# Eight PSUM banks instead of four in the gate and up matmuls of a BitNet feed-forward, and an attention pipeline that hands sixteen instead of eight probability steps to its tail

## The chip, the cores and the metric

The kernel runs on all 8 cores of one Trainium2 chip. Every core executes the same program on its own two sequences (2 x 2048 tokens of 16 x 2048) and exchanges nothing with the others. The metric is the device time in microseconds of the slowest core; lower is better.

## The reference, cut to what matters

One "macaron" layer: half a feed-forward, attention, half a feed-forward, each on a layer-normed input and added to the residual. Weights of the feed-forward are rounded to three levels, its activations to 8 bits. The attention rescales by the running denominator inside every step over 64 keys (`/ l_new` stands in the loop), so it isn't plain softmax: the kernel needs, per query and per block of 64 keys, a running maximum and a running sum.

```
def _flash_tiled(q, k, v, scale):
    ...
    def step(carry, kv):
        o, m, l = carry
        kj, vj = kv
        s = jnp.einsum('bhnqd,bhkd->bhnqk', qb, kj) * scale
        m_new = jnp.maximum(m, s.max(axis=-1))
        p = jnp.exp(s - m_new[..., None])
        alpha = jnp.exp(m - m_new)
        l_new = alpha * l + p.sum(axis=-1)
        o_new = (alpha[..., None] * o + jnp.einsum('bhnqk,bhkd->bhnqd', p, vj)) / l_new[..., None]
        return ((o_new, m_new, l_new), None)
...
def _L0_ffn_ref(x, w_gate, w_up, w_down):
    ...
    gate = jax.nn.silu(_bitlinear(x, w_gate))
    up = _bitlinear(x, w_up)
    return _bitlinear(gate * up, w_down)

x = x + 0.5 * _L0_ffn_ref(_layernorm(x, axis=-1), L0_ffn_w_gate, L0_ffn_w_up, L0_ffn_w_down)
x = x + _L0_attn_ref(_layernorm(x, axis=-1), L0_attn_Wq, L0_attn_Wk, L0_attn_Wv, L0_attn_Wo)
x = x + 0.5 * _L0_ffn_ref(_layernorm(x, axis=-1), L0_ffn_w_gate, L0_ffn_w_up, L0_ffn_w_down)
```

## The kernel before, in words

The program is written out by hand. Each engine has a list of instructions and waits, and `emit`, `wait` and `link` (a wait of an engine for its own last instruction) append to it, so the order in which the Python code calls them is the order on each engine. PSUM is eight banks of 128 x 512 float32. `mm_group` (line 179 on) puts a group of matmuls into one bank after TensorE has waited for that bank's last reader (`bev`), and `evac` reads a bank after its matmuls (`bmm`). Where a helper issues, the profile gives the line of the lambda it was handed.

Stages, in order of time: quantization of the three feed-forward weights (to about 1500 us), feed-forward 1 (to about 4500 us), attention for sequence 0 and for sequence 1 (to about 10900 us), feed-forward 2.

**Feed-forward** (`ffn_sublayer`). Eight tiles of 512 tokens. `stage1` normalizes and quantizes a tile; `evac_cb` drains the eight banks of the previous tile's down projection (line 572); `stage2` transposes the tile (line 600, banks 4 and 5), then walks 2 phases (gate, up) x 8 output chunks `oc` of 512 columns x 4 token chunks `tc`. Each of these is a group of 8 matmuls 128x512 (line 634) into one bank. In the gate phase ScalarE reads the bank with Silu (line 644), in the up phase VectorE reads it with a multiply (line 651). Before, an `oc` uses two banks: 0 and 1 or 2 and 3, `tc` 0 and 2 sharing one and `tc` 1 and 3 the other. The weights of an `oc` (1 MB) go to one of two buffers; SyncE waits for the last matmul of the `oc` that used it before (`wfree`, line 657). After the phases come the second quantization and its transposes (line 731) and the down projection (line 762).

**Attention** (`attn_heads`). 16 heads per sequence, pipelined in two passes.

- Pass A of head h: 64 steps (16 query chunks x 4 key chunks). A step is `passA_mm_max`: a score matmul (line 998, bank 0 or 1), a maximum per 64 keys on VectorE (line 1007), the maximum so far (line 1013), its negation on ScalarE (line 1019) and an exponential on ScalarE (line 1024); and one step later `passA_sum`, a sum per 64 keys on VectorE (line 1033).
- Then `smalls_augT`: the factors per query and block (lines 1047 to 1100 on VectorE, an Exp at 1051 and a Ln at 1071 on ScalarE) and 16 small transposes (line 1117). They give pass B its extra rows of the query operand.
- Pass B of head h: 64 steps `passB_sub`, a score matmul with these rows (line 1156, bank 2 or 3), then the product of the previous step's probabilities with V (`emit_pv`, line 1141, banks 4 to 7), and an exponential (line 1169) on ScalarE. It needs nothing of VectorE.

Pass B of head h-1 runs inside pass A of head h: `passA_loop` issues one `passB_sub` behind each A step while `i < 56`. The remaining eight (`passB_rest`, line 1207) are issued behind the loop, from `smalls_augT`, ahead of its own instructions; four copies of the output (line 1182, `passB_tail`) follow them. So on ScalarE the Exp of line 1051 stands behind the rest and the tail. This happens for 15 heads of each sequence, 30 in all. Head 0 of a sequence has pass A alone, and after head 15's pass A its own pass B runs alone (64 steps).

The new limits decide how many steps lie in the loop:

```
if hB is not None and i < 56:
    passB_sub(hB, i // 4, i % 4)
...
for j in range(56, 64):
    passB_sub(h, j // 4, j % 4)
```

Of the kernel before, what the change touches and what calls it, by code (L numbers as in the profile page):

```python
# [121 lines left out]
def build_program():  # L122
# [70 lines left out]
    def mm_group(matmuls, bank):  # L193
        b.wait("tensor", f"bev{bank}", bank_ev[bank])
        for m in matmuls[:-1]:
            b.emit("tensor", m)
        v = b.emit("tensor", matmuls[-1], tick=f"bmm{bank}")
        bank_mm[bank] = v
        return v

    def evac(eng, fn, bank):
        b.wait(eng, f"bmm{bank}", bank_mm[bank])
        v = b.emit(eng, fn, tick=f"bev{bank}")
        bank_ev[bank] = v
        return v
# [213 lines left out]
    def ffn_sublayer(Bf, x_src, x_dst, tag):  # L419
# [162 lines left out]
        def stage2(it, chain_v):  # L582
# [33 lines left out]
            for phase in range(2):  # L616
                wsrc = wg_q if phase == 0 else wu_q
                if phase == 1:
                    b.wait("vector", *silu_last)
                for oc in range(8):  # L620
                    wp = (phase * 8 + oc) % 2
                    if wfree[wp] is not None:
                        b.wait("sync", *wfree[wp])
                    wl = b.dma(wbuf[:, wp],
                               wsrc[:, oc * 512:(oc + 1) * 512].rearrange(
                                   "(c p) f -> p c f", p=128), f"{tag}wld{wp}")
                    b.wait("tensor", f"{tag}wld{wp}", wl)
                    if phase == 0 and oc == 0:
                        b.wait("tensor", *xq_ev[-1])
                        b.wait("tensor", *xq_ev[-2])  # L630
                    for tc in range(TC):
                        bk = ((phase * 8 + oc) % 2) * 2 + (tc % 2)
                        mms = [
                            (lambda E, ic=ic, tc=tc, wp=wp, bk=bk: E.matmul(  # L634
                                ps[bk][:],
                                xq_fm[:, ic, tc * 128:(tc + 1) * 128],
                                wbuf[:, wp, ic], start=(ic == 0),
                                stop=(ic == 7)))
                            for ic in range(8)]
                        mm_group(mms, bk)  # L640
                        if phase == 0:
                            evac("scalar",
                                 lambda E, tc=tc, oc=oc, bk=bk, d=dqg:
                                 E.activation(
                                     gu[:, tc, oc * 512:(oc + 1) * 512],
                                     ps[bk][:], AF.Silu,
                                     scale=d[:, tc:tc + 1]), bk)
                        else:
                            evac("vector",
                                 lambda E, tc=tc, oc=oc, bk=bk, d=dqu:  # L650
                                 E.scalar_tensor_tensor(  # L651
                                     gu[:, tc, oc * 512:(oc + 1) * 512],
                                     ps[bk][:], d[:, tc:tc + 1],
                                     gu[:, tc, oc * 512:(oc + 1) * 512],
                                     ALU.mult, ALU.mult), bk)
                    bklast = ((phase * 8 + oc) % 2) * 2 + 1
                    wfree[wp] = (f"bmm{bklast}", bank_mm[bklast])
                    if phase == 0:
                        silu_last = (f"bev{bklast}", bank_ev[bklast])
                    else:  # L660
                        up_last = (f"bev{bklast}", bank_ev[bklast])
# [26 lines left out]
            for tc in range(TC):  # L688
# [36 lines left out]
                for g in range(8):  # L725
                    tb = 4 + (g % 2)
                    b.wait("tensor", f"bev{tb}", bank_ev[tb])
                    for j in range(4):
                        oc = g * 4 + j
# [7 lines left out]
                              lambda E, tc=tc, g=g, tb=tb: E.tensor_copy(  # L737
                                  hq_fm[:, g * 4:(g + 1) * 4,
                                        tc * 128:(tc + 1) * 128],
                                  ps[tb][:, 0:512].rearrange(  # L740
                                      "p (a t) -> p a t", a=4)), tb)
# [8 lines left out]
            for oc in range(32):  # L750
# [6 lines left out]
                for dc in range(2):  # L757
                    for tc in range(TC):
                        bk = dc * 4 + tc
                        b.emit("tensor",  # L760
                               lambda E, oc=oc, dc=dc, tc=tc, wp=wp, bk=bk:
# [196 lines left out]
    def attn_heads(Ba, Bh, sq, tag, vdone):  # L958
# [71 lines left out]
        def passA_sum(qc, kq, ev):  # L1030
            bk = kq % 2
            b.wait("vector", f"bev{bk}", ev)
            b.emit("vector", lambda E, qc=qc, kq=kq: E.tensor_reduce(  # L1033
                sc_E[:, qc, kq * 8:(kq + 1) * 8],
                p0a[:, kq * 512:(kq + 1) * 512].rearrange(
                    "p (a x) -> p a x", a=8), AX.X, ALU.add),
                tick=f"{tag}v")
# [96 lines left out]
        def emit_pv(h, kc, qq, ev):  # L1134
            pi = h % 2
            sp = kc % 2
            bk = 2 + qq % 2
            pvb = 4 + qq
            b.wait("tensor", f"bev{bk}", ev)
            b.emit("tensor", lambda E, kc=kc, qq=qq, sp=sp,  # L1140
                   h=h, pi=pi, pvb=pvb: E.matmul(  # L1141
                       ps[pvb][64 * pi:64 * pi + 64, :],
                       v_tm[:, kc, h * 64:(h + 1) * 64],
                       ppt[sp][:, qq * 512:(qq + 1) * 512],
                       start=(kc == 0), stop=(kc == 15),
                       tile_position=(0, 64 * pi)))
            if qq == 3:
                b.tick_last("tensor", f"{tag}pv")

        def passB_sub(h, kc, qq):  # L1150
            pi = h % 2
            ka, qa = k_aug2[pi], q_aug2[pi]
            sp = kc % 2
            bk = 2 + qq % 2
            mm_group([
                (lambda E, kc=kc, qq=qq, bk=bk, ka=ka, qa=qa: E.matmul(  # L1156
                    ps[bk][:], ka[:, kc * 128:(kc + 1) * 128],
                    qa[:, qq * 512:(qq + 1) * 512],
                    start=True, stop=True))], bk)
            if pend_pv[0] is not None:  # L1160
                emit_pv(*pend_pv[0])
                pend_pv[0] = None
            if qq == 0:
                if kc >= 2:
                    b.wait("scalar", f"{tag}pv", b.semval(f"{tag}pv") - 1)
                else:
                    b.wait("scalar", f"{tag}pv", b.semval(f"{tag}pv"))
            ev = evac("scalar", lambda E, qq=qq, bk=bk, sp=sp:
                      E.activation(  # L1169
                          ppt[sp][:, qq * 512:(qq + 1) * 512],  # L1170
                          ps[bk][:], AF.Exp), bk)
            pend_pv[0] = (h, kc, qq, ev)

        def passB_tail(h):
            pi = h % 2
            ch = h // 2
            pvv = b.semval(f"{tag}pv")
            for qq in range(4):
                pvb = 4 + qq
                b.wait("scalar", f"{tag}pv", pvv)  # L1180
                v2 = b.emit("scalar", lambda E, qq=qq, ch=ch, pi=pi,
                            pvb=pvb: E.copy(
                                o_fm[64 * pi:64 * pi + 64, ch,
                                     qq * 512:(qq + 1) * 512],
                                ps[pvb][64 * pi:64 * pi + 64, :]),
                            tick=f"bev{pvb}")
                bank_ev[pvb] = v2
            b.wait("sync", f"{tag}pv", pvv)
            b.emit("sync", lambda E: E.nop(), tick=f"{tag}pB")
            pB_vals[h] = b.semval(f"{tag}pB")  # L1190

        def passA_loop(h, hB=None):
            pend = None
            i = 0
            for qc in range(16):
                for kq in range(4):
                    ev = passA_mm_max(h, qc, kq)
                    if pend is not None:
                        passA_sum(*pend)
                    pend = (qc, kq, ev)  # L1200
                    if hB is not None and i < 56:
                        passB_sub(hB, i // 4, i % 4)
                    i += 1
            passA_sum(*pend)

        def passB_rest(h):
            for j in range(56, 64):
                passB_sub(h, j // 4, j % 4)
            emit_pv(*pend_pv[0])
            pend_pv[0] = None  # L1210
            passB_tail(h)
# [141 lines left out]
```

How the kernel before makes its waits and increments, by code:

```python
    def emit(self, eng, fn, tick=None, tickn=1):  # L57
        if tick is None:
            self.q[eng].append(fn)
            self.last_tick[eng] = None
            return None
        h = self.sem(tick)
        self.semctr[tick] += tickn
        val = self.semctr[tick]
        self.q[eng].append(lambda E, f=fn, h=h, n=tickn: f(E).then_inc(h, n))
        self.last_tick[eng] = (tick, val)
        return val
# [1 line left out]
    def tick_last(self, eng, name, n=1):  # L69
        if self.last_tick[eng] is not None:
            return self.emit(eng, lambda E: E.nop(), tick=name, tickn=n)
        h = self.sem(name)
        self.semctr[name] += n
        val = self.semctr[name]
        last = self.q[eng][-1]
        assert not isinstance(last, tuple)
        self.q[eng][-1] = (lambda E, f=last, h=h, m=n: f(E).then_inc(h, m))
        self.last_tick[eng] = (name, val)
        return val
# [26 lines left out]
            def body(E):  # L106
                for item in self.q[engname]:
                    if isinstance(item, tuple):
                        _, h, val = item
                        E.wait_ge(h, val)
                    else:
                        item(E)
```

## Time and profile before

| what | us |
|---|---|
| median of the 2 timed runs | 13927.4 (13921.9 to 13932.89) |
| the profiled execution, its own time | 13928.67 |
| its span, slowest core (core 1) | 13927.1 |
| shortest span of a core (core 6) | 13869.7 |
| VectorE busy | 6959.5 (50%) |
| TensorE busy | 7426.2 (53%) |
| ScalarE busy | 4769.3 (34%) |

The profile is of one execution; spans are from the first to the last instruction of a core. "Busy" of TensorE is the time in which a matmul was under way, which is more than its array needs, since matmuls overlap. The granted clock is a share of 2.4 GHz: 1.00 is 2.4 GHz, 0.50 is 1.2 GHz. No engine is busy for the whole span, and the limits differ from stage to stage, so stages are read apart.

### The profile page before, as it was taken

To read this page: it belongs to the slowest core of one execution; us is meant where nothing else is said; L and a number is where in the kernel's file an instruction comes from. 1 tells how busy PE (TensorE), PEld (TensorE's weight loads), DVE (VectorE), ACT (ScalarE), POOL (GpSimd) and SP (SyncE) were. 2 spreads that over 40 slices of the span, in tenths; PEclk is the share of its full clock that TensorE was granted. 3 is DMA by queue.
4 is the path that set the end of the run, shared out by engine and by line. 5 is a ranking of instruction groups with operands and counts; after the bars stand their busy time and mean duration, and the time that the engine had idled before them with its cause. 6 is when DMAs were issued, how large, how long until landed. Compare 5 with 4: busy or idle time off the path is not lost.

```text
span 13927.1 us, 103207 instructions; the slowest of 8 cores (13869.7 to 13927.1 us)
## 1 busy us (share of the span) xinstructions
PE 7426.2 (53%) x23820; PEld 2604.7 (19%) x23820; DVE 6959.5 (50%) x12428; ACT 4769.3 (34%) x8372; POOL 6.3 (0%) x12
## 2 busy tenths in 40 slices
PE   0000355555555556666666466666666555555555
PEld 0000122222222211111111211111111222222222
DVE  3556433334433176666664266666665333334433
ACT  0111122222222255555554255555555112222222
POOL 0000000000000000000000000000000000000000
PEclk9999987777788755555556665555555888777778
DMA  3210222222222100000000200000000322222222
GB/s 97 72 72 12 68 85 85 71 73 73 75 76 84 43 2 1 1 1 1 1 1 26 70 3 1 1 1 1 1 1 1 110 85 85 74 73 72 76 73 85
DMA packets 431012, 636.97 MB, mean 46 GB/s; under 512 B 49120, under 2 KB 311392, under 8 KB 426336
## 3 DMA queue, kind: packets, MB, share of 16 engines
q1 hardware_dynamic: 426208, 621.97, 14.0%
q0 software_dynamic: 4224, 8.39, 0.4%
q8 instruction: 227, 3.72, 0.1%
q14 instruction: 353, 2.89, 0.1%
HBM read 554.80 MB, written 83.89 MB: 46 GB/s over the span
## 4 chain that ended last, share of the span: by engine, by line
PE 32%; DVE 31%; ACT 12%; issue 11%; DMA 10%; another core or an unknown queue 2%; DVEq 1%; ACTq 0%; SPq 0%; POOLq 0%
PE psbank L634 13%; DVE t L1007 6%; PE psbank L1141 5%; DMA t<-wd_q 4%; ACT t L1169 4%; PE psbank L762 4%; PE psbank L998 3%; PE psbank L731 3%; DVE t L720 2%; DVE stats L665 2%; DMA t<-x1d 2%; PE psbank L1117 2%; ACT t L706 2%; ACT t L709 2%
## 5 line engine op out<-in xcount | busy, mean ns | idle before, releaser
L634 PE MATMUL psbank<-t 128*128 128x512 bf16 x8192 | 1799.8, 383 | 105.9 <-DMA t<-wg_q 95.8
L1007 DVE TENSOR_REDUCE t<-psbank 128x8 f32<-128x512 f32 x2048 | 1413.2, 690 | 700.4 <-PE psbank L998 656.3
L1141 PE MATMUL psbank<-t 128*64 128x512 bf16 x2048 | 1197.5, 585 | 609.7 <-ACT t L1169 594.3
L1024 ACT ACTIVATE t<-psbank,stats 128x512 f32<-128x512 f32 x2048 | 1407.3, 687 | 311.9 <-ACT stats L1019 17.2
L1033 DVE TENSOR_REDUCE t<-t 128x8 f32<-128x512 f32 x2048 | 1404.4, 686 | 37.2 <-ACT t L1024 24.1
L998 PE MATMUL psbank<-t 64*128 64x512 bf16 x2048 | 1228.2, 600 | 320.3 <-ACT t L1024 311.6
L1169 ACT ACTIVATE t<-psbank 128x512 bf16<-128x512 f32 x2048 | 1205.4, 591 | 113.9 <-PE psbank L1156 107.1
L731 PE MATMUL psbank<-idtf,t 128*128 128x128 f32 x2048 | 426.0, 367 | 1501.6 <-DVE t L720 1462.5
L1156 PE MATMUL psbank<-t 128*128 128x512 bf16 x2048 | 1211.5, 592 | 0.4 <-issue 0.4
L651 DVE SCALAR_TENSOR_TENSOR t<-psbank,stats,t 128x512 f32<-128x512 f32 x512 | 384.6, 751 | 1621.1 <-PE psbank L634 1621.1
L762 PE MATMUL psbank<-t 128*128 128x512 bf16 x4096 | 965.5, 383 | 281.8 <-DMA t<-wd_q 259.1
L634 PEld LDWEIGHTS psbank<-t 128*128 128x128 bf16 x8192 | 805.2, 99 | 1096.5 <-issue 155.1
L1019 ACT ACTIVATE stats<-t 128x1 f32<-128x1 f32 x2048 | 415.4, 203 | 989.6 <-DVE t L1013 962.4
L1117 PE MATMUL psbank<-idtf,t 128*128 128x128 f32 x512 | 229.2, 448 | 923.5 <-DVE t L1112 923.5
L693 ACT ACTIVATE t<-t,stats 128x4096 f32<-128x4096 f32 x64 | 237.4, 3710 | 1413.0 <-DVE stats L678 1188.3
L600 PE MATMUL psbank<-idtf,t 128*128 128x128 f32 x512 | 106.6, 371 | 1075.6 <-DVE t L572 698.5
L328 PE MATMUL psbank<-stats,ones_c 128*1 128x6 f32 x6 | 0.6, 170 | 1253.5 <-DVE stats L324 1253.5
L443 DVE TENSOR_REDUCE stats<-t 128x1 f32<-128x1024 f32 x64 | 77.6, 1212 | 1162.2 <-DMA t<-x 582.2
L731 PEld LDWEIGHTS psbank<-idtf,t 128*128 128x128 f32 x2048 | 318.4, 190 | 1613.3 <-issue 1600.2
L454 ACT ACTIVATE dump<-t 128x1024 f32<-128x1024 f32 x64 | 67.6, 1057 | 1463.4 <-DMA t<-x2d 781.4
L1141 PEld LDWEIGHTS psbank<-t 128*64 128x64 bf16 x2048 | 257.6, 126 | 1529.0 <-issue 1529.0
L762 PEld LDWEIGHTS psbank<-t 128*128 128x128 bf16 x4096 | 371.5, 98 | 871.8 <-issue 506.8
(156 smaller groups left out, 6977.6 us busy)
## 6 DMA issues: line engine op xcount, KB each, us to landing
t<-wg_q SPq DMA_DIRECT2D x128, 1024.0 KB, 5.2
t<-wu_q SPq DMA_DIRECT2D x128, 1024.0 KB, 5.1
t<-wd_q SPq DMA_DIRECT2D x512, 256.0 KB, 2.6
t<-x1d SPq DMA_DIRECT2D x64, 512.0 KB, 3.8
t<-wgT SPq DMA_DIRECT2D x1, 16384.0 KB, 59.0
t<-wuT SPq DMA_DIRECT2D x1, 16384.0 KB, 61.5
t<-wdT SPq DMA_DIRECT2D x1, 16384.0 KB, 54.1
t<-x SPq DMA_DIRECT2D x8, 2048.0 KB, 7.8
```

Of the source, the lines that this page charges most:

```text
L634: (lambda E, ic=ic, tc=tc, wp=wp, bk=bk: E.matmul(ps[bk][:], xq_fm[:, ic, tc * 128:(tc + 1) * 128], wbuf[:, wp, ic], start=(ic == 0), stop ...
L731: E.transpose(ps[tb][:, j * 128:(j + 1) * 128], gu[:, tc, oc * 128:(oc + 1) * 128], idtf[:]))
L762: E.matmul(ps[bk][:], hq_fm[:, oc, tc * 128:(tc + 1) * 128], wdbuf[:, wp, dc * 512:(dc + 1) * 512], start=(oc == 0), stop=(oc == 31)))
L998: E.matmul(ps[bk][:], q_fm[qof:qof + 64, ch, qc * 128:(qc + 1) * 128], k_fm[qof:qof + 64, ch, kq * 512:(kq + 1) * 512], start=True, stop=True,
L1007: E.tensor_reduce(sc_B[:, qc, kq * 8:(kq + 1) * 8], ps[bk][:].rearrange("p (a x) -> p a x", a=8), AX.X, ALU.max))
L1019: E.activation(stats[:, nmcol:nmcol + 1], sc_Mq[:, qc, kq:kq + 1], AF.Copy, bias=0.0, scale=-1.0))
L1024: E.activation(p0a[:, kq * 512:(kq + 1) * 512], ps[bk][:], AF.Exp, bias=stats[:, nmcol:nmcol + 1], scale=1.0), bk)
L1033: b.emit("vector", lambda E, qc=qc, kq=kq: E.tensor_reduce(sc_E[:, qc, kq * 8:(kq + 1) * 8], p0a[:, kq * 512:(kq + 1) * 512].rearrange("p ...
L1117: b.emit("tensor", lambda E, tb=tb: E.transpose(ps[tb][:, 0:128], aughl[:], idtf[:]))
L1141: h=h, pi=pi, pvb=pvb: E.matmul(ps[pvb][64 * pi:64 * pi + 64, :], v_tm[:, kc, h * 64:(h + 1) * 64], ppt[sp][:, qq * 512:(qq + 1) * 512], s ...
L1156: (lambda E, kc=kc, qq=qq, bk=bk, ka=ka, qa=qa: E.matmul(ps[bk][:], ka[:, kc * 128:(kc + 1) * 128], qa[:, qq * 512:(qq + 1) * 512], start= ...
L1169: E.activation(ppt[sp][:, qq * 512:(qq + 1) * 512], ps[bk][:], AF.Exp), bk)
```

## The change

Two edits. In the gate and up phases an `oc` uses four banks, one for each `tc`: banks 0 to 3 for even and 4 to 7 for odd `oc`. In attention, pass B's steps are issued inside pass A's loop only for `i < 48`, and `passB_rest` issues the remaining 16 instead of 8. The number of instructions of each kind stays the same.

```
@@ -629,7 +629,7 @@
                     for tc in range(TC):
-                        bk = ((phase * 8 + oc) % 2) * 2 + (tc % 2)
+                        bk = ((phase * 8 + oc) % 2) * 4 + tc
...
@@ -653,7 +653,7 @@
-                    bklast = ((phase * 8 + oc) % 2) * 2 + 1
+                    bklast = ((phase * 8 + oc) % 2) * 4 + 3
                     wfree[wp] = (f"bmm{bklast}", bank_mm[bklast])
...
@@ -1198,13 +1198,13 @@
-                    if hB is not None and i < 56:
+                    if hB is not None and i < 48:
                         passB_sub(hB, i // 4, i % 4)
...
         def passB_rest(h):
-            for j in range(56, 64):
+            for j in range(48, 64):
                 passB_sub(h, j // 4, j % 4)
```

TensorE in the gate phase of the first tile, first `oc`, banks as numbered in the program; before:

```order
L634 MATMUL psbank0<-t16,t12 128x512 [waits f1wld0,bev5,bmm5,bev0]
L634 MATMUL psbank0<-t16,t12 128x512 x7
L634 MATMUL psbank1<-t16,t12 128x512 [waits bev1]
L634 MATMUL psbank1<-t16,t12 128x512 x7
L634 MATMUL psbank0<-t16,t12 128x512 [waits bev0]
L634 MATMUL psbank0<-t16,t12 128x512 x7
```

and now:

```order
L634 MATMUL psbank0<-t16,t12 128x512 [waits f1wld0,bev5,bmm5,bev0]
L634 MATMUL psbank0<-t16,t12 128x512 x7
L634 MATMUL psbank1<-t16,t12 128x512 [waits bev1]
L634 MATMUL psbank1<-t16,t12 128x512 x7
L634 MATMUL psbank2<-t16,t12 128x512 x8
L634 MATMUL psbank3<-t16,t12 128x512 x8
```

The third group no longer waits for the reader of the first.

TensorE at the end of pass A of head 1, where L998 is a step of pass A and L1156 with L1141 a step of pass B; before (the eight L998 are the last steps of the loop, and the rest begins behind them):

```order
L1156 MATMUL psbank<-t 128x512
L1141 MATMUL psbank<-t 64x512
L998 MATMUL psbank<-t 128x512
L1156 MATMUL psbank<-t 128x512
L1141 MATMUL psbank<-t 64x512
L998 MATMUL psbank<-t 128x512 x8
```

and now:

```order
L998 MATMUL psbank<-t 128x512 x16
L1156 MATMUL psbank<-t 128x512
L1141 MATMUL psbank<-t 64x512
L1156 MATMUL psbank<-t 128x512
L1141 MATMUL psbank<-t 64x512
L1156 MATMUL psbank<-t 128x512
```

Eight pairs have moved from between the A steps to behind them. ScalarE between pass A of head 1 and the small operations, where L1169 is the exponential of a pass-B step, L1182 the output copies and L1051 the Exp that VectorE's factors wait for; before:

```order
L1169 ACTIVATE t<-psbank 128x512 x8
L1182 CAST t<-psbank 64x512 x4
L1051 ACTIVATE t<-t 128x64
```

and now:

```order
L1169 ACTIVATE t<-psbank 128x512 x16
L1182 CAST t<-psbank 64x512 x4
L1051 ACTIVATE t<-t 128x64
```

L1051 now has sixteen exponentials in a row ahead of it.

## Rows read from the trace of the kernel before

**Rows 1.** The page: busy time of engines, and 40 slices of the span.

```profile
PE 7426.2 (53%) x23820; PEld 2604.7 (19%) x23820; DVE 6959.5 (50%) x12428; ACT 4769.3 (34%) x8372; POOL 6.3 (0%) x12
...
PE   0000355555555556666666466666666555555555
...
PEclk9999987777788755555556665555555888777778
```

**Rows 2.** Windows: stretch, length, busy us (and count) of engines, clock, DMA share, GB/s.

```profile
1956.00:2064.00 108.00, 107.61 (x498) 48.46 (x496) 23.43 (x32) 21.68 (x32) 0.00 (x0) 1.00 0.45 142
5012.00:5130.00 118.00, 95.56 (x172) 19.43 (x172) 84.69 (x177) 77.14 (x171) 0.00 (x0) 0.50 0.00 1
5131.00:5141.00 10.00, 3.73 (x7) 0.61 (x6) 9.02 (x19) 6.25 (x14) 0.00 (x0) 0.50 0.00 0
```

**Rows 3.** Timeline in pass A's loop: start, length, instruction, idle time before it.

```profile
5901.51 0.60 PE L998 MATMUL psbank<-t 64*128 64x512 bf16 x1
...
5902.22 0.69 DVE L1007 TENSOR_REDUCE t<-psbank 128x8 f32<-128x512 f32 x1 [0.40 <-PE psbank L998]
5902.25 0.59 ACT L1169 ACTIVATE t<-psbank 128x512 bf16<-128x512 f32 x1
...
5902.98 0.61 PE L1141 MATMUL psbank<-t 128*64 128x512 bf16 x1 [0.32 <-ACT t L1169]
...
5925.42 0.60 PE L998 MATMUL psbank<-t 64*128 64x512 bf16 x1
```

**Rows 4.** Timeline, head 1's last eight steps of pass A, without pass B.

```profile
5133.57 0.58 PE L998 MATMUL psbank<-t 64*128 64x512 bf16 x1 [1.43 <-ACT t L1024]
...
5141.03 0.58 PE L998 MATMUL psbank<-t 64*128 64x512 bf16 x1 [0.92 <-ACT t L1024]
```

**Rows 5.** Groups of instructions: the first VectorE operation behind the rest.

```profile
L1054 DVE TENSOR_TENSOR t<-t 128x512 f32<-128x512 f32 x32 | 22.2, 692 | 278.9 <-ACT t L1051 278.9
```

**Rows 6.** Timeline, TensorE in head 1's rest: score matmuls, before and after the clock rises.

```profile
5141.55 0.61 PE L1156 MATMUL psbank<-t 128*128 128x512 bf16 x1
...
5145.34 0.61 PE L1156 MATMUL psbank<-t 128*128 128x512 bf16 x1
...
5148.66 0.61 PE L1156 MATMUL psbank<-t 128*128 128x512 bf16 x1
...
5149.77 0.39 PE L1156 MATMUL psbank<-t 128*128 128x512 bf16 x1
...
5150.42 0.39 PE L1156 MATMUL psbank<-t 128*128 128x512 bf16 x1
```

**Rows 7.** Windows, columns as in rows 2: three rests, one serial stretch, pass B alone.

```profile
5141.55:5149.77 8.22, 6.68 (x14) 1.40 (x13) 2.62 (x6) 4.75 (x10) 0.00 (x0) 0.50 0.00 1
5149.77:5152.03 2.26, 1.79 (x6) 0.50 (x5) 0.00 (x0) 1.39 (x3) 0.00 (x0) 1.00 0.00 0
5154.03:5187.26 33.23, 6.71 (x15) 2.73 (x15) 16.77 (x88) 4.79 (x18) 0.00 (x0) 0.50 0.00 0
5310.88:5320.45 9.57, 8.31 (x16) 1.73 (x15) 2.62 (x6) 5.55 (x11) 0.00 (x0) 0.50 0.01 3
...
6324.56:6330.80 6.24, 4.99 (x10) 1.03 (x9) 2.62 (x6) 3.75 (x8) 0.00 (x0) 0.50 0.00 0
...
7552.94:7563.04 10.10, 9.33 (x17) 1.93 (x18) 0.00 (x0) 5.11 (x10) 0.00 (x0) 0.50 0.00 0
7563.04:7606.00 42.96, 37.30 (x111) 11.11 (x110) 0.00 (x0) 32.94 (x56) 0.00 (x0) 1.00 0.00 1
```

**Rows 8.** Timeline, the last head's pass B alone, score matmuls.

```profile
7563.70 0.39 PE L1156 MATMUL psbank<-t 128*128 128x512 bf16 x1
...
7574.46 0.39 PE L1156 MATMUL psbank<-t 128*128 128x512 bf16 x1
```

**Rows 9.** Line 634, TensorE's matmuls: what ended its idle time (us, times).

```profile
  DMA t<-wg_q: 95.8, 16
  ACT t L644: 4.6, 10
```

**Rows 10.** Groups of instructions: the first of ScalarE in each gate phase.

```profile
L644 ACT ACT_TABLE_LOAD x16 | 20.5, 1283 | 138.6 <-PE psbank L634 138.6
```

More of the change, by code:

```diff
@@ L631, in stage2 @@
                     for tc in range(TC):
-                        bk = ((phase * 8 + oc) % 2) * 2 + (tc % 2)
+                        bk = ((phase * 8 + oc) % 2) * 4 + tc
                         mms = [
@@ L655, in stage2 @@
                                      ALU.mult, ALU.mult), bk)
-                    bklast = ((phase * 8 + oc) % 2) * 2 + 1
+                    bklast = ((phase * 8 + oc) % 2) * 4 + 3
                     wfree[wp] = (f"bmm{bklast}", bank_mm[bklast])
@@ L1200, in passA_loop @@
                     pend = (qc, kq, ev)
-                    if hB is not None and i < 56:
+                    if hB is not None and i < 48:
                         passB_sub(hB, i // 4, i % 4)
@@ L1206, in passB_rest @@
         def passB_rest(h):
-            for j in range(56, 64):
+            for j in range(48, 64):
                 passB_sub(h, j // 4, j % 4)
```

## The prediction

> **What bounds the kernel now.** I read the page first. No engine is near full over the span, TensorE at 53% and VectorE at 50% [rows 1], and TensorE's clock is at about half in the attention slices and higher in the feed-forward. So each edit has to be priced in its own stage. I then asked for windows over three stretches and, inside them, the timeline.
>
> *Gate and up matmuls.* In a window of 108 us in the second tile TensorE is busy 107.6 us at clock 1.00 [rows 2]. 498 matmuls in 108 us are 0.217 us each, and eight of them, one group, 1.73 us. ScalarE (21.68 us in 32 instructions, 0.68 each) and VectorE (23.43 in 32, 0.73 each) read one bank per group, in turn by phase. A bank that is shared by `tc` 0 and 2 has the whole of `tc` 1's group, 1.73 us, to be read in. The stage is bound by TensorE's array at 2.4 GHz, and its PSUM wait is already hidden.
>
> *Attention, the joint loop.* In a window of 118 us no engine is full: VectorE 84.7, ScalarE 77.1, TensorE 95.6 at clock 0.50 [rows 2]. The timeline shows a ring: score matmul, VectorE's maximum, ScalarE's exponentials of A and then of B, then the product with V, which waits for B's exponential (idle 0.32 us), and behind that product, in TensorE's order, the next score matmul [rows 3]. From 5901.51 to 5925.42 there are 12 steps, so a joint step takes 23.91 / 12 = 1.993 us.
>
> *Pass A alone.* The last eight steps of the loop, without pass B, are faster: five steps from 5133.57 to 5141.03, 7.46 / 5 = 1.492 us each [rows 4]. VectorE is busy 9.02 of 10 us there [rows 2], so this is VectorE's rate.
>
> *The rest.* Behind the loop come eight steps of pass B, with VectorE idle: its next operation, L1054, waits 278.9 us over 32 heads for the Exp that stands behind the rest on ScalarE [rows 5]. Everything in the rest is therefore on the path that sets the end. Its speed depends on the clock. In head 1 the clock is 0.50 for 8.22 us from the rest's first matmul and then 1.00 [rows 7]. At 0.50, three steps from 5145.34 to 5148.66 take 3.32 us, 1.107 each [rows 6]. At 1.00, in the last head's pass B alone, 14 steps from 7563.70 to 7574.46 take 10.76 us, 0.769 each [rows 8], and there ScalarE (0.59 us per exponential) is what takes most of the step.
>
> **The change part by part.**
>
> *Edit 1, eight banks.* It can remove only the wait of L634 for ScalarE's L644, 4.6 us in ten waits [rows 9]. They come at the start of the gate phases, where a table load of 1.28 us stands ahead of the first Silu [rows 10]: 1.28 + 0.68 is more than one group's 1.73. The larger wait, 95.8 us for the first weights of each of 16 tiles, isn't touched: the load stands behind `evac_cb`'s wait on SyncE, and `wfree` names the same matmul under another bank number. New waits: odd chunks now use banks 4 to 7, whose last readers are the transposes' copies and L572. Both are ahead of the first gate matmul anyway, and the transposes of line 731 in banks 4 and 5 come behind two reductions that already wait for the last up bank. Price: between -4.6 and 0. Part of the gain may turn into waiting for the next weights; I take -3.
>
> *Edit 2, what leaves the loop.* Eight joint steps per head become eight steps of pass A alone: 8 x (1.993 - 1.492) = 4.0 us less per head. Nothing else changes in them, since the A step's own instructions keep their order, and the eight A-only steps in rows 4 show the state that sixteen will have.
>
> *Edit 2, what goes to the rest.* Eight more steps at the end, with no VectorE work beside them: L1054 waits for them in full. The first steps of the rest are as now, so the question is only at which clock the added ones run. The clock rises 8.22, 9.57 and 6.24 us after the rest's first matmul in the three heads of rows 7. The eight steps of now need about that long: in head 1 the eighth starts 8.87 us after the first [rows 6]. So the added eight, which follow, find the clock at 1.00. Pass B alone keeps 1.00 for at least 42.96 us after a rise at 10.10 us [rows 7], so it will hold for six more. The added steps cost 8 x 0.769 = 6.15 us. Bounds: 8 x 1.107 = 8.86 if the clock stays at 0.50. From below, if the clock were at 1.00 from the rest's start: its first two steps take 3.79 us because pass A's last exponentials stand ahead on ScalarE, and 13 more at 0.769 make 13.8 us from first to last start, against 8.87 now, so 4.9 for the added work. I take 6.15, since the rows of pass B alone have the same instructions at the same place in the clock's course.
>
> *Sum.* Per head +6.15 - 4.00 = +2.15 us; over 30 heads +64.4; with edit 1's -3, +61. The profiled execution took 13928.67 (span 13927.1), which is 1.3 above the median of 13927.4. On the profiled one the sum is 13990, on the median 13989. I give 13989.
>
> A rule that speaks against my reading of the clock: by the Trainium skill, "TensorE: Matmul & The Clock Gate", section "A second HAM failure mode: psum-queue depth-cycling", a kernel that moves through PSUM banks in each iteration leaves TensorE idle for moments between groups, and its clock then swings between the two levels. The rest does just that, with two score banks. The trace of pass B alone doesn't agree: 1.00 over 42.96 us [rows 7]. By the rule the added steps would cost up to the 0.50 price; that is the first rival.
>
> **The rivals.**
>
> 1. *The clock doesn't hold, or comes late, in the longer rest.* For it: it rises only after 6.2 to 9.6 us, in one of three heads only when the rest is nearly over, and the longer A-only stretch ahead leaves TensorE less busy (3.73 of 10 us) than the joint loop. Against: A-only steps already precede every rest, and the clock is 0.50 in both stretches, so there is nothing to lose. Price: 8.86 - 4.00 = 4.86 per head, +146, less 3: 14070.
> 2. *Not slower: the clock stays up.* A longer stretch at 2.4 GHz could carry over into the transposes and the first part of the next joint loop. There each matmul is 0.22 us shorter (0.61 against 0.39, rows 6), and the ring over two steps contains two of them in a row, so a joint step would gain about 0.2 us. It decides from about 11 such steps, 20 us of the next loop, per head: that pays back the 2.15. With 12 it would be 30 x 2.4 = -72, 13917. Against: the serial stretch is 33 us with TensorE busy 6.7, and it already has clock 0.50 right behind a rest that ended at 1.00 [rows 7].
> 3. *The change does less than it says.* The clock is up early, with the lower bound: 4.9 - 4.0 = +0.9 per head, +28, less 3: 13952. Against it, every rest in rows 7 starts at 0.50.
> 4. *Edit 1 costs.* Eight banks could bring a wait that two hid, if a reader of banks 4 to 7 is late. At one group per chunk and tile, 1.7 us x 16 tiles, this is +28: 14017. No row speaks for it.
>
> **How the numbers follow.** Forecast, 13989: 82 in 100. Rival 1: 6. Rival 2: 4. Rival 3: 4. Rival 4: 4. The forecast's own spread is the per-step prices (0.02 us on eight steps in 30 heads is 5 us), the spread of the median (5 us) and heads whose clock rises late (one or two added steps at 1.107, 0.34 us more each, at most 20 us over 30 heads). That gives 13975 to 14015. I widen it to take in rival 4 and part of 1 and 3: 13965 to 14035. Within 2% (about what a measurement of this kernel can tell from no change) is everything from 13649 to 14206, and all the cases lie inside: 98 in 100. Slower by over 2% would need 9.3 us per head, more than the added steps cost without any saving: 1. Faster by over 2%: 1.
>
> **What would show it.** Right: L1007 in the loop at 1.99 us per step for 48 steps and 1.49 for 16; the rest's first matmul 4.0 us earlier after the loop's start than now; L1156 at 0.39 us from about the eighth step of the rest, at 0.77 per step; L1054's wait for L1051 up from 278.9 by 30 x 6.15 to about 463; L634's idle time for L644 gone, for the weights unchanged. Wrong: L1156 at 0.61 us late in the rest; a granted clock over 0.50 in the joint loop; an A-only step far from 1.49; a new releaser for L634.

## The result

The changed kernel takes 14019.2 us in the median (17 runs, 13982.0 to 14067.2), the kernel before 13960.6 (16 runs, 13921.9 to 13999.3). The ratio is 1.0042, with a 95% interval of 1.0029 to 1.0056. The forecast was 13989 against 13927.4, a ratio of 1.0044. The kernel before came out 33 us slower over 16 runs than in the two on which the forecast stood, so the ratio and the difference are what the forecast can be held against: +61 us forecast, +58.7 measured. The time by itself, 14019, lies nearer to rival 4's 14017 than to 13989.

The profiled execution of the changed kernel has a span of 14055.5 us on its slowest core (core 0), which is 128 us more than before and twice what the runs show. In that execution the cores of one die, 0 to 3, ran TensorE at a lower clock in some stages that neither edit touches, so the total is read from the runs. Windows over the same query and key matmuls of sequence 1, on core 0 and on core 4 (columns as in rows 2):

```profile
7977.00:8111.00 134.00, 132.71 (x500) 55.56 (x512) 0.00 (x0) 37.61 (x63) 0.00 (x0) 0.81 0.12 28
```

```profile
7916.00:8028.00 112.00, 111.50 (x508) 50.23 (x509) 0.00 (x0) 37.51 (x63) 0.00 (x0) 0.98 0.15 34
```

The heads can be read in this profile all the same. Their time in a sequence is the distance from the first operand copy of head 0 (L984) to the first matmul of the output projection (L1251). Two rows of the kernel before, core 1, from the views of these lines (count, shortest/median/longest in ns, first and last start):

```profile
L984 DVE COPY t<-t x32: 684/688/691, 4884.9 to 10580.3; 64x2048 bf16<-64x2048 bf16 x32
L1251 PE MATMUL psbank<-t x512: 376/379/634, 7617.2 to 10906.2; 128*128 128x512 bf16 x171
```

and of the changed kernel, core 1:

```profile
L984 DVE COPY t<-t x32: 684/688/692, 4886.9 to 10664.2; 64x2048 bf16<-64x2048 bf16 x32
L1251 PE MATMUL psbank<-t x512: 376/434/634, 7650.8 to 10990.6; 128*128 128x512 bf16 x171
```

2732.3 us before, 2763.9 after: +31.6 for 15 heads, 2.11 us per head, where 2.15 was forecast. Twice that, for two sequences, is +63. All eight cores and both sequences agree: 2728.6 to 2734.4 us before, 2759.8 to 2765.1 after, on average +31.1.

**The loop.** Timeline of TensorE, changed kernel, core 1, head 1: a joint step, another twelve steps later, and two A-only steps:

```profile
5084.95 0.60 PE L998 MATMUL psbank<-t 64*128 64x512 bf16 x1
...
5108.81 0.60 PE L998 MATMUL psbank<-t 64*128 64x512 bf16 x1
...
5119.70 0.58 PE L998 MATMUL psbank<-t 64*128 64x512 bf16 x1 [1.47 <-ACT t L1024]
...
5139.10 0.58 PE L998 MATMUL psbank<-t 64*128 64x512 bf16 x1 [0.92 <-ACT t L1024]
```

The joint step takes 23.86 / 12 = 1.988 us, as in [rows 3]. The thirteen A-only steps take 19.40 / 13 = 1.492, as in [rows 4]. From the first L984 to the first matmul of this head's rest are 252.7 us (5139.62 - 4886.9), and 256.7 before (5141.55 in [rows 6], less 4884.9): 3.9 us less, where eight times 0.50 is 4.0.

**The rest.** Windows over the same head's rest:

```profile
5139.62:5146.42 6.80, 5.54 (x11) 1.15 (x10) 2.62 (x6) 4.13 (x9) 0.00 (x0) 0.51 0.00 0
5146.43:5155.50 9.07, 7.51 (x23) 2.21 (x22) 0.00 (x0) 6.68 (x12) 0.00 (x0) 1.00 0.00 1
```

The clock rises 6.8 us after the rest's first matmul, inside the spread of [rows 7], and stays at 1.00 to the end. What VectorE waits for it, in the groups of instructions (core 1), which answers to [rows 5]:

```profile
L1054 DVE TENSOR_TENSOR t<-t 128x512 f32<-128x512 f32 x32 | 22.2, 692 | 460.7 <-ACT t L1051 460.7
```

278.9 became 460.7 us: 181.8 over 30 heads, 6.06 us for eight steps.

**Gate and up matmuls.** What ended the idle time of TensorE before line 634, core 1, as in [rows 9]:

```profile
  DMA t<-wg_q: 101.2, 22
  DMA t<-wu_q: 2.5, 6
```

The 4.6 us of waits for L644 are gone. The weights' waits, 95.8 us before, are 101.2 here and 104.1 on core 0; with the banks as before, in the run of edit 2 alone, they are 95.4 on core 1, and there L644's waits are still 3.2 us.

### The profile page after: what moved, and what is told of

Read it like the earlier page. It is cut to its first block, busy times and chain, and to the rows that moved or that the text cites. A ratio compares the mean times of both kernels' runs of the same rounds, so it can differ in the third digit from the quotient of the medians.

```text
span 14055.5 us, 102781 instructions; the slowest of 8 cores (13934.0 to 14055.5 us)
## 1 busy us (share of the span) xinstructions
PE 7313.0 (52%) x23394; PEld 2610.2 (19%) x23820; DVE 6936.3 (49%) x12428; ACT 4791.8 (34%) x8372; POOL 6.3 (0%) x12
## 4 chain that ended last, share of the span: by engine, by line
PE 32%; DVE 32%; ACT 12%; issue 11%; DMA 10%; another core or an unknown queue 2%; DVEq 1%; ACTq 0%; SPq 0%; POOLq 0%
PE psbank L634 13%; DVE t L1007 7%; PE psbank L1141 5%; DMA t<-wd_q 4%; ACT t L1169 4%; PE psbank L762 3%; PE psbank L998 3%; PE psbank L731 2%; DVE t L720 2%; DVE stats L665 2%; DVE t L1033 2%; PE psbank L930 2%; PE psbank L1117 2%; DMA t<-x1d 2%
## 5 line engine op out<-in xcount | busy, mean ns | idle before, releaser
L634 PE MATMUL psbank<-t 128*128 128x512 bf16 x8030 | 1834.2, 390 | 118.8 <-DMA t<-wg_q 104.1
L1024 ACT ACTIVATE t<-psbank,stats 128x512 f32<-128x512 f32 x2048 | 1407.2, 687 | 311.2 <-ACT stats L1019 16.4
L998 PE MATMUL psbank<-t 64*128 64x512 bf16 x2048 | 1223.8, 598 | 554.6 <-ACT t L1024 532.0
L1141 PE MATMUL psbank<-t 128*64 128x512 bf16 x2048 | 1141.5, 557 | 600.6 <-ACT t L1169 562.0
L1169 ACT ACTIVATE t<-psbank 128x512 bf16<-128x512 f32 x2048 | 1205.7, 591 | 153.1 <-PE psbank L1156 133.3
L762 PE MATMUL psbank<-t 128*128 128x512 bf16 x4000 | 953.0, 382 | 297.2 <-DMA t<-wd_q 265.7
L1156 PE MATMUL psbank<-t 128*128 128x512 bf16 x1922 | 1082.5, 563 | 0.4 <-issue 0.4
L644 ACT ACTIVATE t<-psbank,stats 128x512 f32<-128x512 f32 x512 | 350.6, 687 | 525.8 <-PE psbank L634 523.6
```

Source lines behind the costliest of these rows:

```text
L634: (lambda E, ic=ic, tc=tc, wp=wp, bk=bk: E.matmul(ps[bk][:], xq_fm[:, ic, tc * 128:(tc + 1) * 128], wbuf[:, wp, ic], start=(ic == 0), stop ...
L762: E.matmul(ps[bk][:], hq_fm[:, oc, tc * 128:(tc + 1) * 128], wdbuf[:, wp, dc * 512:(dc + 1) * 512], start=(oc == 0), stop=(oc == 31)))
L998: E.matmul(ps[bk][:], q_fm[qof:qof + 64, ch, qc * 128:(qc + 1) * 128], k_fm[qof:qof + 64, ch, kq * 512:(kq + 1) * 512], start=True, stop=True,
L1024: E.activation(p0a[:, kq * 512:(kq + 1) * 512], ps[bk][:], AF.Exp, bias=stats[:, nmcol:nmcol + 1], scale=1.0), bk)
L1141: h=h, pi=pi, pvb=pvb: E.matmul(ps[pvb][64 * pi:64 * pi + 64, :], v_tm[:, kc, h * 64:(h + 1) * 64], ppt[sp][:, qq * 512:(qq + 1) * 512], s ...
L1156: (lambda E, kc=kc, qq=qq, bk=bk, ka=ka, qa=qa: E.matmul(ps[bk][:], ka[:, kc * 128:(kc + 1) * 128], qa[:, qq * 512:(qq + 1) * 512], start= ...
```

## The experiments

Each is the kernel before with one edit. Ratios are to the kernel before, run on the same chip in turn. Beside the ratio stands, for each, the time of sequence 0's heads on core 1, read as above (before: 2732.3).

### Edit 1 alone

```
-  bk = ((phase * 8 + oc) % 2) * 2 + (tc % 2)
+  bk = ((phase * 8 + oc) % 2) * 4 + tc
-  bklast = ((phase * 8 + oc) % 2) * 2 + 1
+  bklast = ((phase * 8 + oc) % 2) * 4 + 3
```

> Edit 1 alone: four banks per output chunk in the gate and up matmuls, pass B's limit left at 56. My theory (the stage is bound by TensorE's array, PSUM's wait was hidden): 0 to -4.6 us, ratio 0.9997 to 1.0000, line 634's idle time for line 644 gone and the rest as before. Rival (the new bank numbers cause a wait for a late reader of banks 4 to 7): +28 us, ratio 1.002, with a new releaser of line 634.

Measured: ratio 1.0001, interval 0.9987 to 1.0014; heads 2733.5. Waits of line 634, slowest core:

```profile
  DMA t<-wg_q: 103.3, 19
  DMA t<-wu_q: 2.2, 4
```

L644 is gone from the releasers and no new reader of a bank came; two waits for L605, the transposes' copies, are 2.1 us in all and were 2.3 before. The edit does what it says, and what it removes is too small to measure. A cost of 28 us (1.002) lies outside the interval, but not far: the medians are 24 us apart (13964.4 and 13940.0, of 12 and 21 runs), the means 7. That there is no such cost rests as much on the releasers as on the times.

### Edit 2 alone

```
-  if hB is not None and i < 56:
+  if hB is not None and i < 48:
-  for j in range(56, 64):
+  for j in range(48, 64):
```

> Edit 2 alone: limit 48, banks as before. My theory (eight joint steps at 1.993 become eight A-only steps at 1.492, and the added rest steps cost 0.769 each at clock 1.00): +64 us, ratio 1.0046, and each sequence's 16 heads 32 us longer. Rival (the added steps run at clock 0.50): +146, ratio 1.0105. Rival (the loss came from edit 1 or from both together): under +20, ratio under 1.0015.

Measured: ratio 1.0055 (1.0038 to 1.0073); heads 2762.5, +30.2, where 32 was expected. L1054 waits 458.8 us on the slowest core, against 278.9. The whole of the change is here. 1.0105 and 1.0015 are both outside.

### Limit 40

```
-  if hB is not None and i < 56:
+  if hB is not None and i < 40:
-  for j in range(56, 64):
+  for j in range(40, 64):
```

> Limit 40, banks as before: 24 steps of pass B in the rest. My theory (a fixed price per moved step, since the clock is already at 1.00 and stays there): twice edit 2 alone, 30 x 2 x 2.15 = +129 us, ratio 1.0093. Rival (the price is in the switch from the joint loop to the rest, not in the steps): the same as edit 2 alone, +64, ratio 1.0046. Rival (the clock falls back in a longer rest): +210, ratio 1.015.

Measured: ratio 1.0116 (1.0092 to 1.0140); heads 2803.8, +71.5, so +143 for both sequences and 4.77 per head, where +129 and 4.30 were expected. The price is paid per moved step, not per switch. The group of L1054, slowest core, and a window in one rest of 24 steps (core 2):

```profile
L1054 DVE TENSOR_TENSOR t<-t 128x512 f32<-128x512 f32 x32 | 22.2, 693 | 654.2 <-ACT t L1051 654.2
```

```profile
5118.00:5132.00 14.00, 11.86 (x35) 3.53 (x35) 0.00 (x0) 10.53 (x19) 0.00 (x0) 1.00 0.00 1
```

The clock stays at 1.00 for the 14 us of the window. By the trace's clock records it does so in all 240 rests of the eight cores, from its rise to the last product, so the rival that it falls back is out here too. The third eight added steps cost 654.2 - 460.7 = 193.5 us, 6.45 per head, a little more than the second (6.06). The clock records fit that: on average over the 240 rests the clock rose 7.2 us after the start of pass A's last maximum in the changed kernel and 8.2 us here, and a later rise leaves more steps at 1.107.

### Limit 64

```
-  if hB is not None and i < 56:
+  if hB is not None and i < 64:
-  for j in range(56, 64):
+  for j in range(64, 64):
```

> Limit 64, banks as before: no step of pass B behind the loop but the last product with V. My theory: 8 more joint steps cost 8 x 0.50 = 4.0 us per head; from the last maximum of pass A to line 1051 there are now 12.2 us, and without the rest pass A's last exponential (to 2.4 us), one exponential of B (0.6), one product (0.6 and some 0.3 of gaps) and the copies (2.0) make 5.9, so 6.3 saved; net -2.3 per head, -69 us, ratio 0.995. Rival (the first eight steps of the rest are paid at clock 0.50 or hide pass A's tail, so that they differ from the ones the change added): if they cost 1.107 each, 8.9 saved, net -4.9 per head, -146, ratio 0.9895; if pass A's tail hid most of them, under 4.0 saved and the kernel not faster, ratio 1.000 or more.

Measured: ratio 0.9939 (0.9919 to 0.9960); heads 2681.5, -50.8, or -3.39 per head where -2.3 was expected. The direction and the order are those of my theory, the size is not, and neither rival's number fits. L1054's group, slowest core:

```profile
L1054 DVE TENSOR_TENSOR t<-t 128x512 f32<-128x512 f32 x32 | 22.2, 692 | 77.9 <-ACT t L1051 77.9
```

The rest gives back (278.9 - 77.9) / 30 = 6.70 us per head, 0.4 more than I had counted. The larger part of the miss is in the loop, which got longer by only 6.70 - 3.39 = 3.3 us, not 4.0. The timeline of the kernel before shows why. These are VectorE's maxima in head 1; pass B's last step in the loop is beside the first of them:

```profile
5129.31 0.69 DVE L1007 TENSOR_REDUCE t<-psbank 128x8 f32<-128x512 f32 x1 [0.37 <-PE psbank L998]
...
5131.34 0.69 DVE L1007 TENSOR_REDUCE t<-psbank 128x8 f32<-128x512 f32 x1 [0.45 <-PE psbank L998]
...
5132.84 0.68 DVE L1007 TENSOR_REDUCE t<-psbank 128x8 f32<-128x512 f32 x1
```

The first of the eight A-only steps (to 5131.34) still takes 2.03 us, because pass B's last step is ahead of it on the engines. So the first eight steps that leave the loop save only 7 x 0.50 = 3.5 us, and each eight after them 4.0. From the first to the last maximum of the loop, on average over the eight cores, are 125.5, 122.1, 118.1 and 114.2 us for limits 64, 56, 48 and 40: 3.4, 3.9 and 3.9 between them. The change went from 56 to 48 and met the full 4.0.

### One bank per chunk

```
-  bk = ((phase * 8 + oc) % 2) * 2 + (tc % 2)
+  bk = (phase * 8 + oc) % 2
-  bklast = ((phase * 8 + oc) % 2) * 2 + 1
+  bklast = (phase * 8 + oc) % 2
```

> The opposite of edit 1: one bank per output chunk in the gate and up matmuls, so that each group waits for the reader of the group right before it; limit 56. My theory (two banks hide the reader because a group of 1.73 us is longer than a reader of 0.69 to 0.75 us): three groups of each chunk now wait for one reader and its handshakes, about 1.0 us, 16 tiles x 16 chunks x 3 = 768 waits, +770 us, ratio 1.055, with TensorE's clock in the stage down if the gaps cost it. Rival (bank reuse is never on the path of this stage, whatever the number): ratio 1.00.

Measured: ratio 1.063 (1.0588 to 1.0672), +878 us between the means. Expected were +770, at 1.0 us per wait. Waits of line 634, and its timeline in a gate phase (slowest core):

```profile
  DVE t L651: 387.8, 384
  ACT t L644: 377.4, 384
```

```profile
2000.79 0.69 ACT L644 ACTIVATE t<-psbank,stats 128x512 f32<-128x512 f32 x1 [2.13 <-PE psbank L634]
2001.63 1.89 PE L634 MATMUL psbank<-t 128*128 128x512 bf16 x8 [0.93 <-ACT t L644]
2003.61 0.69 ACT L644 ACTIVATE t<-psbank,stats 128x512 f32<-128x512 f32 x1 [2.13 <-PE psbank L634]
2004.44 3.61 PE L634 MATMUL psbank<-t 128*128 128x512 bf16 x16 [0.93 <-ACT t L644]
```

All 768 waits are there. From 2001.63 to 2004.44 a group takes 2.81 us, 1.08 more than its 1.73, and 768 x 1.08 is 829 of the 878 us; the other 49 weren't traced to a line. Bank reuse can bound this stage; with two banks per chunk it no longer does, so four had nothing to win. That is the reason for edit 1's zero, shown from the other side.

### The product with V two steps behind its exponential, limits 56, 64 and 48

These test my reading of the joint step [rows 3]: that it is a ring which runs through TensorE's wait at L1141. The list of pending products holds two steps instead of one; the wait of ScalarE before it overwrites a probability buffer is moved with it, and the two places that issue the last product now empty the list (not shown). Limits 64 and 48 are set as above.

```
-        pend_pv = [None]
+        pend_pv = []
...
-            if pend_pv[0] is not None:
-                emit_pv(*pend_pv[0])
-                pend_pv[0] = None
+            if len(pend_pv) == 2:
+                emit_pv(*pend_pv.pop(0))
             if qq == 0:
-                if kc >= 2:
-                    b.wait("scalar", f"{tag}pv", b.semval(f"{tag}pv") - 1)
-                else:
-                    b.wait("scalar", f"{tag}pv", b.semval(f"{tag}pv"))
+                b.wait("scalar", f"{tag}pv", b.semval(f"{tag}pv"))
...
-            pend_pv[0] = (h, kc, qq, ev)
+            pend_pv.append((h, kc, qq, ev))
```

> Limit 56, banks as before, but the product with V is issued two steps of pass B behind its exponential's step instead of one, so that in the joint loop TensorE does not stand at it. My theory of the joint step (a ring through that wait): the ring opens, and the step goes to what TensorE needs for three matmuls issued back to back at clock 0.50, 3 x 0.54 = 1.62 us, or to VectorE's and ScalarE's 1.50 to 1.55 if the clock rises; -0.37 to -0.5 us on 56 steps of 30 heads, -620 to -820 us, ratio 0.941 to 0.955. Rival (the engines' own work and the bank waits set 1.99 us, the wait at the product is slack): ratio 0.995 to 1.00.

Measured: ratio 0.9548 (0.9517 to 0.9579), -623 us between the medians, the small end of what was expected; heads 2414.0. Timeline and a window of the joint loop, slowest core (the exponential of pass B is L1165 in this file):

```profile
5083.69 0.60 PE L998 MATMUL psbank<-t 64*128 64x512 bf16 x1
...
5084.23 0.61 PE L1156 MATMUL psbank<-t 128*128 128x512 bf16 x1
...
5084.77 0.63 PE L1141 MATMUL psbank<-t 128*64 128x512 bf16 x1
5084.82 0.59 ACT L1165 ACTIVATE t<-psbank 128x512 bf16<-128x512 f32 x1
...
5085.33 0.60 PE L998 MATMUL psbank<-t 64*128 64x512 bf16 x1
...
5103.37 0.60 PE L998 MATMUL psbank<-t 64*128 64x512 bf16 x1
```

```profile
5500.00:5555.00 55.00, 55.00 (x102) 11.18 (x101) 49.53 (x102) 46.05 (x101) 0.00 (x0) 0.50 0.00 1
```

L1141 no longer has an idle time before it. Twelve steps take 19.68 us, 1.640 each, and TensorE is busy 55.00 of 55 us at clock 0.50. So the ring was the bound of the joint step. What follows it is TensorE: its matmuls start 0.54, 0.54 and 0.56 us apart in every step, 0.547 on average. The low clock alone doesn't make that. The first gate matmuls of a tile run at a granted clock of 0.50 too (window 2328.0 to 2332.5 of the kernel before), and there the weight loads, one for each matmul, follow each other at 0.427 us (nine in 3.84 us):

```profile
2328.34 0.15 PEld L634 LDWEIGHTS psbank<-t 128*128 128x128 bf16 x1 [0.27 <-issue]
...
2332.18 0.15 PEld L634 LDWEIGHTS psbank<-t 128*128 128x128 bf16 x1 [0.28 <-issue]
```

A matmul of the joint loop takes 0.12 us longer than one of those, about what its own weight load takes (0.10 to 0.13 us). Over three matmuls that is 0.36 us, more than the 0.15 by which the step of 1.640 lies above pass A's 1.492. Whether it is the load was not tested.

> As the run with the later product, with limit 64. My theory: a joint step then costs only 0.0 to 0.13 us more than one of pass A alone, and a step of the rest 0.67 to 0.77, so moving the last eight steps into the loop saves 5 to 6 us per head: another -150 to -180 us against limit 56, ratio 0.93 to 0.943 to the kernel before. Rival (pass A's tail hides the first steps of the rest): under -100 us against limit 56.

Measured: ratio 0.9457 (0.9428 to 0.9487); heads 2335.8, which is 78.2 less than with limit 56, 5.2 us per head, -156 for both sequences. The medians, of four runs each, are 133 us apart. By the heads the gain is in the range that was expected, by the runs it is a little under it, and the ratio is above the 0.943 that was its upper end; the rival, under 100 us, fits neither. This is the fastest version of the study: 13186 us against 13942 of the kernel before.

> As the run with the later product, with limit 48, the changed kernel's. My theory: the price of moving eight steps to the rest grows from 2.0 us per head to 0.77 x 8 - 8 x (0.0 to 0.13) = 5.1 to 6.1, +155 to +185 us against the same kernel with limit 56, since the loop has more room for them. Rival (the price stays as measured, 2.0 per head): +62.

Measured: ratio 0.9638 (0.9606 to 0.9670); heads 2478.7, +64.7 to limit 56, 4.3 us per head, +129 for both sequences (+110 between the medians of four runs each). That is twice the price of the same move in the kernel as it was, so the rival is out, but it is under the 5.1 (and +155) that my theory gave at the least. A joint step costs 1.640 - 1.492 = 0.15 more than an A-only one, not at most 0.13, and the rest is cheaper: L1054 waits 427.5 us here and 265.9 with limit 56, 161.6 / 30 = 5.4 per head, 0.67 per step, and not 0.77. Score matmuls in a rest of this run, after the clock's rise (core 1):

```profile
5092.23 0.39 PE L1156 MATMUL psbank<-t 128*128 128x512 bf16 x1
...
5096.82 0.39 PE L1156 MATMUL psbank<-t 128*128 128x512 bf16 x1
```

Seven steps take 4.59 us, 0.656 each: the product no longer holds up the next score in the rest either.

## Why the prediction was right

It was right, and its steps can be held against the measurements one by one.

- *Gate and up matmuls bound by the array; edit 1 worth 0 to -4.6.* Right. The waits for L644 went from 4.6 us to none, the ratio of the edit alone is 1.0001, and one bank per chunk shows that two had hidden the reader. The -3 that was taken for it is below what the runs can tell.
- *Eight joint steps save 4.0.* Right: 1.988 and 1.492 us per step after the change. The step price holds for this move only; for the eight steps between limits 64 and 56 it is 3.3 to 3.5, which the limit-64 run brought out.
- *Eight more steps in the rest cost 6.15.* 6.06 by L1054's wait. The term rests on two readings. First, that VectorE has nothing to do meanwhile, so all of it is on the path; L1054's wait rose as a whole. Second, that the added steps find the clock at 1.00. The rule of the Trainium skill ("TensorE: Matmul & The Clock Gate", section "A second HAM failure mode: psum-queue depth-cycling") that was weighed there would have had the clock swing; the 240 rests of 16 steps and the 240 of 24 stayed at 1.00 once they had reached it. One sign came early: in head 1, L1156 is at 0.39 us from the sixth step of the rest, not the eighth; over all rests the clock rose 7.2 us after the start of pass A's last maximum, and 7.7 before. Steps at 1.107 us last 0.34 us longer than at 0.769, so that is about 0.1 us per head, enough for the 0.1 between 6.15 and 6.06.
- *The total.* 2.15 us per head forecast, 2.11 read on core 1. +61 forecast, +58.7 between the medians. The runs' interval, +40 to +78 us, is much wider than the miss of 2, so it is the heads and not the total that confirm the sum so closely. That the median landed inside 13965 to 14035 owes something to the widening of the range: the kernel before had itself moved up by 33 us.
- *Rival 1 (0.50 in the added steps)* is out by the windows and the limit-40 run. *Rival 2 (the clock carries over)* is out: the joint loop of the changed kernel is at 1.988 us as before. *Rival 3 (clock up from the rest's start)* is out: 0.51 over the first 6.8 us. *Rival 4 (edit 1 costs)* is out by edit 1 alone; its +28 was worked out as one group per tile (1.7 us x 16), though its text says per chunk and tile. As ratios to 13927.4 the four rivals' times are 1.0102, 0.9993, 1.0018 and 1.0064, all outside the interval of 1.0029 to 1.0056.

Why did a change that takes work out of a loop that was slow make the kernel slower? In the loop a step of pass B costs 0.50 us, since pass A's work goes on beside it; behind the loop it costs 0.77, since nothing does. The Trainium skill says in "Perfetto Trace Analysis", section "Optimization Strategy", that where the most contended engine changes over time, interleaving the regimes may improve performance. The four limits agree, with heads at 2681.5, 2732.3, 2762.5 and 2803.8 us for 64, 56, 48 and 40.

What stays open is why the clock rises in the rest and not in the joint loop (below). No run was made for it.

## What to carry to other kernels

Price a moved step by what it costs at each place, not by how busy the place looks: here the loop looked crowded, yet a step in it cost less than one in the empty tail. If the loop's engines all have idle time, look in the timeline for a ring through an instruction that waits while others stand behind it on its engine. Issuing that instruction one step later gave 623 us here, where moving the boundary by eight steps changed the time by 59 us one way and about 85 the other. Before adding buffers, compare the time of a reader with the work that lies between two uses of its bank; here the 4.6 us of idle time that the profile charged to the reader were all there was to win.

## What the runs showed that I had not expected

The granted clock can't be told from TensorE's busy share. In the joint loop with the later product TensorE is busy 55.00 of 55 us, without a gap, and the granted clock stays at 0.50; by the clock records it is at 0.50 in all 240 joint loops of that run. In the gate matmuls with one bank per chunk TensorE stops for 0.93 us behind three groups of four, and the clock is 1.00 (slowest core):

```profile
2000.00:2100.00 100.00, 72.59 (x316) 28.52 (x313) 6.01 (x8) 21.30 (x31) 0.00 (x0) 1.00 0.31 96
```

The stretches differ in their matmuls. In the joint loop two of three use half of the array (64 rows in L998, 64 columns in L1141), those of line 634 all use 128 x 128, and in the rest, where the clock rises, L1156 with 128 x 128 alternates with L1141. Whether that has to do with it wasn't tried. It is worth knowing, since the fastest version still spends its joint loop at a granted clock of 0.50.
